# Decay products with 128 columns per batch, and the keys' decays in steps on ScalarE

**Profile.** How to read it: one execution, slowest core, us unless ns; L and a number is a source line. 1 busy time by engine, 2 the same in 40 slices (tenths; PEclk the granted TensorE clock), 3 DMA queues, 4 the chain that set the end, 5 groups by cost and what they waited for, 6 DMA issues and landing times.

```text
span 898.6 us, 15351 instructions
## 1 busy us (share of the span) xinstructions
PE 842.1 (94%) x4956; PEld 689.4 (77%) x4956; DVE 670.3 (75%) x1328; ACT 499.6 (56%) x1324; POOL 542.4 (60%) x544
## 2 busy tenths in 40 slices
PE   3699999999999999999999999999999967889986
PEld 3688888888888888888888888888878843555554
DVE  7636878677777777786878687867787779888973
ACT  2545665666655756565656566656665525444431
POOL 0446867767676757675858676676776716443320
PEclk9899999999999999999999999999999999999998
DMA  7501011111100110111010101100100000000000
GB/s 249 145 29 47 13 48 27 38 32 36 36 25 24 36 36 24 31 41 36 13 48 24 36 13 48 44 28 24 25 24 24 1 1 1 1 24 13 13 24 23
DMA packets 26782, 31.67 MB, mean 35 GB/s; under 512 B 2624, under 2 KB 15168, under 8 KB 26704
## 3 DMA queue, kind: packets, MB, share of 16 engines
q1 hardware_dynamic: 26704, 30.70, 11.4%
HBM read 28.59 MB, written 2.10 MB: 34 GB/s over the span
## 4 chain that ended last, share of the span: by engine, by line
PE 80%; DVE 9%; issue 5%; POOL 3%; ACT 2%; DMA 0%; SPq 0%; POOLq 0%; DVEq 0%; ACTq 0%
PE bank L546 6%; PE bank L544 6%; PE bank L545 6%; PE bank L611 6%; PE bank L612 6%; PE bank L601 6%; PE bank L586 6%; PE bank L574 6%; PE bank L505 4%; PE bank L507 3%; PE bank L506 3%; PE bank L555 3%; PE bank L563 3%; PE bank L595 3%; PE bank L533 2%
## 5 line engine op out<-in xcount | busy, mean ns | idle before, releaser
L1602 POOL TENSOR_TENSOR qr<-qs,cst 128x512 f32<-128x512 f32 x64 | 83.1, 1298 | 152.9 <-ACT qs L951 152.9
L544 PE MATMUL bank<-wq_hi,hT_hi 128*128 128x512 f32 x256 | 110.3, 431 | 0.0
L959 ACT ACTIVATE eq<-qs,qmx 128x128 f32<-128x128 f32 x256 | 99.7, 398 | 13.9 <-DVE qmx L1273 13.9
L951 ACT ACTIVATE qs<-bank 128x512 f32<-128x512 f32 x64 | 38.2, 598 | 122.7 <-PE bank L546 122.7
L611 PE MATMUL bank<-wo_hi,oF 128*128 128x512 f32 x256 | 104.1, 407 | 0.7 <-ACT oF L984 0.7
L1273 DVE TENSOR_REDUCE qmx<-qs 128x4 f32<-128x512 f32 x64 | 43.8, 685 | 77.6 <-ACT qs L951 77.6
L546 PE MATMUL bank<-wq_hi,hT_lo 128*128 128x512 f32 x256 | 101.5, 397 | 0.0
L545 PE MATMUL bank<-wq_lo,hT_hi 128*128 128x512 f32 x256 | 100.6, 393 | 0.0
L612 PE MATMUL bank<-wo_lo,oF 128*128 128x512 f32 x256 | 100.5, 393 | 0.0
L505 PE MATMUL bank<-wkv_hi,hT_hi 128*128 128x256 f32 x256 | 87.5, 342 | 8.2 <-ACT v L900 3.5
L1595 POOL TENSOR_TENSOR qswap<-qs,cst 128x256 f32<-128x256 f32 x128 | 91.6, 738 | 0.0
(11 more groups left out here) (187 smaller groups left out, 2360.5 us busy)
## 6 DMA issues: line engine op xcount, KB each, us to landing
raw<-in_Wq SPq DMA_DIRECT2D x32, 256.0 KB, 2.8
raw<-in_Wo SPq DMA_DIRECT2D x32, 256.0 KB, 2.7
xs<-in_x SPq DMA_DIRECT2D x8, 256.0 KB, 4.4
raw<-in_Wk SPq DMA_DIRECT2D x16, 128.0 KB, 2.3
raw<-in_Wv SPq DMA_DIRECT2D x16, 128.0 KB, 2.9
ctx_sb<-in_ctxT SPq DMA_DIRECT2D x4, 512.0 KB, 6.9
out_x<-fin SPq DMA_DIRECT2D x8, 256.0 KB, 2.0
raw<-in_AT SPq DMA_DIRECT2D x4, 256.0 KB, 2.7
```

Of the source, the lines that this page charges most:

```text
L544: pe.matmul(Qp[:, :], hi[c], wq_hi[k % 2][:, c, :], start=(c == 0), stop=False)
L959: op = act.activation(eq[:, g, :], qs[:, g, :], ACT.Exp, bias=qmx[:, g:g + 1], accum_out=qsm[:, g:g + 1])
```

**Timings so far.**

| what | value |
| --- | --- |
| median of 3 runs | 900.18 us (900.05 to 901.62) |
| the profiled execution, its own time | 900.8 us |
| its span in the trace | 898.6 us |
| granted clock of TensorE, mean | 0.986 of full speed |
| TensorE busy (products) | 842.1 us, 94% |
| VectorE busy | 670.3 us, 75% |
| GpSimd busy | 542.4 us, 60% |
| ScalarE busy | 499.6 us, 56% |
| chain of work that ended last, share of TensorE | 80% |

**Computes.**

```python
k = hidden_states @ Wk                # 8 key heads, 32 query heads, D = 128; x is 8 batches of 128 tokens
gs = log_sigmoid(k) / 16.0            # the gates are made from the keys
qs, ks = softmax(q), softmax(k)
def step(S, x):                       # o_lin: a scan over the tokens t
    q_t, k_t, v_t, g_t = x
    S = S * exp(g_t)[..., None] + k_t[..., None] * v_t[..., None, :]
    return (S, einsum('bhk,bhkv->bhv', q_t, S))
o_ = 0.5 * sliding_window_attn(rope(q), rope(k), v) + 0.5 * o_lin
```

**Change tried.** The decay products have 128 columns per batch, for the queries' exponents alone; the four batches of a quad lie side by side in the bank and follow one another without a wait between them. The columns of the block middles, whose own exponent is zero, carry the distance from one middle to the next instead. ScalarE makes three exponentials per quad from the bank: the queries' decays, the steps between middles, and, with the sign turned, the keys' decays within their own block. VectorE sets the middle columns of the two decay tiles to one and multiplies the keys with the decays of their own block. The keys as seen from the later query blocks are then made on ScalarE, batch by batch: three copies, each of the columns before it scaled by one step, each waiting for the one before. They stand behind the queries' exponentials of the step, and those of a quad's first batch ahead of them one step later. Besides, the second key-value weight piece is prepared one step earlier, the keys' and values' copies stand ahead of the gates' copy, the keys' sum and the gates' place on VectorE are in the step with w = 1, and on GpSimd the last part of the keys' rotation and the keys' normalisation each stand one step later.

```diff
-            units.append(("kv", k + 2, 0, 8 * k + 7))
-            units.append(("kv", k + 2, 1, 8 * k + 8))
+            units += [("kv", k + 2, 0, 8 * k + 7), ("kv", k + 2, 1, 8 * k + 7)]
...
     ab[:, :] = (upto - upto[:, mid]) / GATE_NORM
+    for i in range(1, NB):
+        ab[:, MID[i]] = (upto[:, MID[i]] - upto[:, MID[i - 1]]) / GATE_NORM
...
-        def decays(m, y):
-            if y == 0:
-                pe.wait_ge(glo_ok, m + 1)
-                pe.wait_ge(ksT_ok, m + 1)
-            else:
-                pe.wait_ge(dec_ok, HALF * m + y)
...
-            pe.matmul(Kp[:, 0:P + LT], g_hi[:, y, :], ab[:, :], start=True, stop=False)
-            pe.matmul(Kp[:, 0:P + LT], g_lo[:, y, :], ab[:, :], start=False, stop=True).then_inc(dec_ps, 1)
+        def decays(m):
+            pe.wait_ge(glo_ok, m + 1)
+            pe.wait_ge(ksT_ok, m + 1)
...
+            for y in range(HALF):
+                pe.matmul(Kp[:, y * P:(y + 1) * P], g_hi[:, y, :], ab[:, :], start=True, stop=False)
+                mm = pe.matmul(Kp[:, y * P:(y + 1) * P], g_lo[:, y, :], ab[:, :], start=False, stop=True)
+            mm.then_inc(dec_ps, 1)
...
         def linear_scores(n):
             b = n % B
-            if n % HALF == 0:
-                pe.wait_ge(kd_ok, n // HALF + 1)
+            pe.wait_ge(kd_ok, n + 1)
...
-            act.activation(dec[:, HALF * (m % 2) + y, :], Kp[:, 0:P + LT], ACT.Exp).then_inc(dec_ok, 1)
+        def exp_dec(m):
...
+            act.activation(dq[:, of:of + HALF, :], turned, ACT.Exp).then_inc(dq_ok, 1)
...
+            act.activation(step[:, of:of + HALF, :], turned[:, :, MID[1]::BLK], ACT.Exp).then_inc(step_ok, 1)
...
+            act.activation(dk[:, :, :], turned, ACT.Exp, scale=-1.0).then_inc(dk_ok, 1)
+
+        def step_keys(n):
+            b = n % B
+            if n % HALF == 0:
+                act.wait_ge(step_ok, n // HALF + 1)
+                act.wait_ge(kd_own, n // HALF + 1)
+            if n >= B:
+                act.wait_ge(l_ps, n - B + 1)
+            for i in range(1, NB):
+                if i > 1:
+                    act.wait_ge(kd_steps, 2 * n + i - 1)
+                act.activation(kd[:, b, LO[i]:LO[i] + BLK * i], kd[:, b, LO[i - 1]:LO[i]], ACT.Copy,
+                               scale=step[:, b, i - 1:i]).then_inc(kd_steps if i < NB - 1 else kd_ok, 1)
...
+            if w == 1 and steps(n, 1):
+                step_keys(n - 1)
             if steps(n, 0):
                 exp_q(n)
+            if w and steps(n, 0):
+                step_keys(n)
             if units:
                 hi(units[0])
...
         def decay_k(m):
...
+            dve.memset(dq[:, of:of + HALF, mids], 1.0).then_inc(ones_in, 1)
+            dve.wait_ge(dk_ok, m + 1)
+            dve.memset(dk[:, :, mids], 1.0).then_inc(ones_in, 1)
...
             for i in range(NB):
-                to = dec[:, of:of + HALF, P + LO[i]:P + LO[i] + LW[i]]
-                op = dve.tensor_tensor(to, ksT[:, :, 0:LW[i]], to, ALU.mult)
-            op.then_inc(kd_ok, 1)
+                at_i = LO[i] + BLK * i
+                op = dve.tensor_tensor(kd[:, of:of + HALF, at_i:at_i + BLK], ksT[:, :, BLK * i:BLK * (i + 1)],
+                                       dk[:, :, BLK * i:BLK * (i + 1)], ALU.mult)
+            op.then_inc(kd_own, 1)
...
             if steps(n, 0):
                 rotate_q(n)
-            if w == 0:
-                m = quad(n, 4)
-                if m is not None and m >= 1:
-                    rotate_k_add(m)
             if steps(n, 0):
                 normalise_q(n)
-            if w == 1:
-                m = quad(n, 3)
+            if w == 2:
+                m = quad(n, 2)
                 if m is not None and m >= 1:
                     normalise_k(m)
...
+            if w == 1:
+                m = quad(n, 3)
+                if m is not None and m >= 1:
+                    rotate_k_add(m)
```

More of the change, by code:

```diff
@@ L46 @@
 K_AB = K_ML + HID
-K_ALL = K_AB + P + LT
+K_ALL = K_AB + P
+MID = [BLK * i + BLK // 2 - 1 for i in range(NB)]
 def constants():
@@ L63, in constants @@
     mid = BLK * (t // BLK) + BLK // 2 - 1
[L64 to L68, removed]
+    ab = c[:, K_AB:K_AB + P]
+    ab[:, :] = (upto - upto[:, mid]) / GATE_NORM
+    for i in range(1, NB):
+        ab[:, MID[i]] = (upto[:, MID[i]] - upto[:, MID[i - 1]]) / GATE_NORM
     row = t % BLK
@@ L163, in program @@
     xs = sb("xs", [P, B, HID])
-    dec = sb("dec", [P, B, P + LT])
+    dq = sb("dq", [P, B, P])
+    kd = sb("kd", [P, B, LT])
     krT = sb("krT", [P, B, WIN + P])
@@ L186, in program @@
     cst = sb("cst", [P, K_AB])
-    ab = sb("ab", [P, P + LT], F32R)
+    ab = sb("ab", [P, P], F32R)
+    dk = sb("dk", [P, HALF, P])
+    step = sb("step", [P, B, NB - 1])
     cs = sb("cs", [P, R_ALL])
@@ L322, in program @@
     dec_ps = sem("dec_ps")
-    dec_ok = sem("dec_ok")
+    dq_ok = sem("dq_ok")
+    dk_ok = sem("dk_ok")
+    step_ok = sem("step_ok")
+    ones_in = sem("ones_in")
+    kd_own = sem("kd_own")
+    kd_steps = sem("kd_steps")
     kd_ok = sem("kd_ok")
@@ L463, in _ @@
         sp.dma_start(cst[:, K_COS:K_AB], consts[:, K_COS:K_AB]).then_inc(consts_in, 16)
-        sp.dma_start(dec[:, B - 1, :], consts[:, K_AB:K_ALL]).then_inc(sums_in, 16)
+        sp.dma_start(kd[:, B - 1, 0:P], consts[:, K_AB:K_ALL]).then_inc(sums_in, 16)
         load(4)
@@ L497, in project_kv @@
                 if pair == 0 and m >= 2:
-                    pe.wait_ge(dec_ok, HALF * (m - 1))
+                    pe.wait_ge(dk_ok, m - 1)
                 if pair == 1 or m == 1:
@@ L523, in transpose_ks @@
             mm.then_inc(ksT_ps, 1)
-        def decays(m, y):
-            if y == 0:
-                pe.wait_ge(glo_ok, m + 1)
-                pe.wait_ge(ksT_ok, m + 1)
-            else:
-                pe.wait_ge(dec_ok, HALF * m + y)
-            if m == 0 and y == 0:
+        def decays(m):
+            pe.wait_ge(glo_ok, m + 1)
+            pe.wait_ge(ksT_ok, m + 1)
+            if m == 0:
                 pe.wait_ge(ab_ok, 1)
-            pe.matmul(Kp[:, 0:P + LT], g_hi[:, y, :], ab[:, :], start=True, stop=False)
-            pe.matmul(Kp[:, 0:P + LT], g_lo[:, y, :], ab[:, :], start=False, stop=True).then_inc(dec_ps, 1)
+            for y in range(HALF):
+                pe.matmul(Kp[:, y * P:(y + 1) * P], g_hi[:, y, :], ab[:, :], start=True, stop=False)
+                mm = pe.matmul(Kp[:, y * P:(y + 1) * P], g_lo[:, y, :], ab[:, :], start=False, stop=True)
+            mm.then_inc(dec_ps, 1)
         def project_q(n, part):
@@ L585, in linear_scores @@
             for i in range(NB):
-                mm = pe.matmul(Lp[:, i * P:(i + 1) * P], dec[:, b, P + LO[i]:P + LO[i] + P], qdT[:, i, :],
+                mm = pe.matmul(Lp[:, i * P:(i + 1) * P], kd[:, b, LO[i]:LO[i] + P], qdT[:, i, :],
                                start=True, stop=True)
@@ L680, in _ @@
             w = n % HALF
-            m_kv, m_turn, m_dec = quad(n, 8 - w), quad(n, 1), quad(n, 0)
+            m_kv, m_turn = quad(n, 8 - w), quad(n, 1)
             if m_kv is not None and m_kv < 2:
@@ L685, in _ @@
                 project_q(n, 0)
-            if w == 0 and m_dec is not None:
-                decays(m_dec, 1)
             if w == 3 and m_turn is not None:
@@ L707, in _ @@
                 project_o(n - 3)
-            if w == 0 and m_dec is not None:
-                decays(m_dec, 2)
             if w == 3 and m_turn is not None:
@@ L727, in _ @@
                 project_kv(m_kv, w - 1, 1)
-            if w == 0 and m_dec is not None:
-                decays(m_dec, 3)
             if steps(n, 1):
@@ L732, in _ @@
             if w == 3 and m_turn is not None:
-                decays(m_turn, 0)
+                decays(m_turn)
         def xtranspose(t):
@@ L773, in tokens @@
             else:
-                pe.wait_ge(dec_ok, N)
+                pe.wait_ge(dk_ok, NQ)
             for c in range(C):
@@ L922, in gate_hi @@
             if m:
-                act.wait_ge(dec_ps, HALF * m)
+                act.wait_ge(dec_ps, m)
             act.activation(g_hi[:, :, :], gate[:, :, :], ACT.Copy).then_inc(ghi_ok, 1)
@@ L936, in copy_ksT @@
             if m:
-                act.wait_ge(kd_ok, m)
+                act.wait_ge(kd_own, m)
             act.activation(ksT[:, :, :], Kp[:, :].rearrange("p (y s) -> p y s", y=HALF), ACT.Copy).then_inc(ksT_ok, 1)
-        def exp_dec(m, y):
-            act.wait_ge(dec_ps, HALF * m + y + 1)
+        def exp_dec(m):
+            turned = Kp[:, :].rearrange("p (y s) -> p y s", y=HALF)
+            of = HALF * (m % 2)
+            act.wait_ge(dec_ps, m + 1)
             if m >= 2:
-                act.wait_ge(l_ps, HALF * (m - 1))
-            act.activation(dec[:, HALF * (m % 2) + y, :], Kp[:, 0:P + LT], ACT.Exp).then_inc(dec_ok, 1)
+                act.wait_ge(qdT_ok, HALF * (m - 1))
+            act.activation(dq[:, of:of + HALF, :], turned, ACT.Exp).then_inc(dq_ok, 1)
+            if m >= 2:
```

(52 more changed lines are left out.)

**Outcome.** Slower: a run takes 1.9% more time than it did.

The kernel after takes 917.57 us (median of 4 runs, 916.3 to 918.95); the kernel before took 900.39 us beside it. The ratio is 1.0188 (95% interval 1.0175 to 1.0202): the change costs 17 us. The profiled execution took 916.3 us, its span is 914.5 us at a mean granted clock of 0.983.

A forecast was written before the change was run, and what follows sets the result against it. The prediction took TensorE, busy for 94% of the span, to bound the kernel. It summed 900 minus 12 (decay products) plus 5 (ScalarE's delay) plus 1 (later query copy) to about 894 us, range 884 to 907.

The forecast's parts named there:

- what the change takes out of TensorE's queue is gained: Decay products on TensorE, busy 94% of the span: about 0.8 us saved per quad, 12 us over 16 quads.
- The price of a product with 128 columns: Decay products on TensorE: eight would take about the 1.05 us of eight plain-type passes of 128 columns.
- The way to the other side: Decay products at 0.26 us each, two plain passes: loss of 0.3 us per quad, about 908 us; slower given 0.30.
- ScalarE pays: Key steps, 1.2 to 1.4 us a chain, delay the turned keys' copy; decay products wait 0.3 us per quad, 5 us.
- The 1 us for a later query copy: Query copy coming later: may give back another 1 to 2 us; entered in the sum as plus 1.
- VectorE's work hardly changes: VectorE's work under the change: hardly different, with no term in the sum.
- the moves on GpSimd: Keys' rotation taken from in front of the queries' normalisation, keeping that chain behind TensorE; no separate size given.
- the slack of the turned keys: Turning step: the turned keys' copy ended at 301.85, needed at 302.81, 0.96 us to spare before the key-step chain.

**Why the prediction was wrong.**

The prediction was 894 us (884 to 907), faster; the kernel after takes 917.57 us in place of 900.39.

The main cause of the 17 us is a new wait of TensorE in the step with w = 2, the third of the four steps that share keys (a quad): it waits for ScalarE to copy keys and values out of their bank, 21.6 us in all in place of 3.5 us. The copies overwrite the keys that the gates are made from and wait for the gates, which VectorE now makes later for two reasons, and neither has to do with the narrow products. First, the keys' sum was put ahead of the gates (0.76 us); putting the gates first again brings the kernel to 902.55 us. Second, GpSimd's last addition of the keys' rotation was put beside VectorE's two weight pieces; putting it one step earlier brings the kernel to 898.33 us. With the gates first and the addition one step earlier, the wait is back at 3.2 us and the kernel takes 889.68 us. That rotation's move alone, made in the kernel before, costs 21 us.

The two engines hold each other up: beside the addition the two weight pieces took 2.42 us in place of 1.35 us, and the addition 1.72 us in place of 1.29 us. The three alone would take 1.35 + 1.29 = 2.64 us one after another; together they filled 2.42 us, 328.40 to 330.82, so little was done at once. They took turns: the first piece took 0.74 us, then the addition ended, at 330.28, and the second piece, begun at 329.07, took 1.75 us and ended at 330.82. The Trainium skill, page "SBUF — State Buffer", section "SBUF: two separate sides", says that VectorE, when it works with two inputs from SBUF (the on-chip memory), and GpSimd, when it reads SBUF, need the same pair of ports, and that the one that starts first holds it for a whole instruction while the other is blocked. The trace agrees: what the pair took is near the sum of the durations (2.42 against 2.64 us) and not the longer of the two (1.35 us).

Point by point:

- That what the change takes out of TensorE's queue is gained, unless another engine then comes late: right, 12 us put and about 10 seen. The first and the last step of a quad (w = 0 and w = 3), where the decay products were and are, together got 0.64 us shorter per quad, about 10 us in 16 quads. With the new wait removed the kernel lands 11 us below the kernel before (889.68 against 900.87 us).
- The price of a product with 128 columns, put at that of a pass of the plain type, 0.13 us: near. Eight took 0.92 us, 0.11 us each. It was partly luck, as no row had this type with 128 columns, and the 1.05 us read for eight plain passes runs to the modelled end of the last one; from start to start (344.60 to 345.41 in the kernel before) they took 0.81 us. The way to the other side that the prediction named, 0.26 us each, did not happen (by its own terms it gave 910 us and not 908); the kernel got slower in another way.
- "ScalarE pays": right in kind, too large in size. The chain of key steps took 1.11 us (1.2 to 1.4 had been put), and the copy of the turned keys lost its slack of 0.96 us. With two of three key steps left out the last step of a quad (w = 3) got 0.14 us shorter, where 0.3 us per quad had been put. With them left out TensorE's new wait stayed (21.1 us), so it does not come from ScalarE's key steps.
- The 1 us for a later query copy had no row behind it. With the gates first and the addition one step earlier, the steps with w = 1 and w = 2 have their old lengths (11.43 and 11.44 us against 11.42 and 11.46), so nothing of it is seen.
- "VectorE's work hardly changes", with the moves on GpSimd counted as nothing but a help to the queries' chain: this is the step that failed. Both were put at nothing or nearly so in the sum, and they cost 18 us of TensorE's waiting (21.6 against 3.5 us). VectorE's busy time did not grow (668.5 us against 670.3 us), but its order did, and its order was what mattered: counted from ScalarE's copy of the queries, the gates began 1.88 us later. The moves on GpSimd were read for GpSimd's own chain alone; what stands beside them on VectorE was not looked at.
- The rows that would have told it were in the trace before: the copies of keys and values ended 0.06 us before TensorE used the bank, with ScalarE's copy of the gates ahead of them idle for 2.45 us until VectorE had made these. The prediction looked at the slack of the turned keys alone. That TensorE hardly waited for the copies did not mean that they came early; it was a chain of VectorE, ScalarE and TensorE with almost none.

The sum by steps: 1.48 us more in the step with w = 2 in 14 quads are 20.7 us; 0.64 us less in the other steps of each quad give back about 10 us; a later step with w = 2, without projections of keys and values, in which the late gates hold up ScalarE's copy of the turned queries, takes 12.94 in place of 9.55 us, 3.4 us more. Together about 14 of the 16 us by which the spans differ. The rest lies behind the loop, where TensorE's granted clock was 0.81 to 0.84 on average in three stretches of 10 us, between its levels of 1.2 and 2.4 GHz, and in one stretch before (0.83); TensorE had been busy for 7.3 of the 10 us ahead of them, at full clock. The cause of this rest stays open.

**What to carry to other kernels.**

When a queue is full, its waits say nothing of how near the other engines are; list for each transfer to it when the source was ready and when it was used (here 0.06 us apart), and ask of each move of a change what then stands ahead of that source. An operation that is moved to idle time of GpSimd has to be held against what VectorE does in the same microseconds, not against GpSimd's own load: 1.07 us of delay came from an addition of 1.29 us. Here it did not have to be kept away from all of VectorE's work, only from work that TensorE waits for: one step earlier the addition slowed VectorE's products of keys and decays from 0.98 to 2.08 us, and TensorE's step there kept its length. Where a change of several parts loses, undo the moves beside its core one by one; here the change without the two moves gained 11 us, and they hid it.

**What was not expected of the hardware.**

Of VectorE and GpSimd, working at once, both slowed: VectorE's weight pieces from 848 to 1097 ns (query weights) and from 998 to 1235 ns (output weights) on average, GpSimd's addition from 1334 to 1698 ns, by nothing but the place of that addition, one step earlier or not. And a product of the decays' type (fp32r) with 128 columns costs about what one of 256 columns does, from start to start: 0.11 us (350.19 to 350.30 in the kernel after) against 0.12 us (329.05 to 329.17 in the kernel before, key and value projections); 448 columns cost 0.20 us (352.49 to 352.69 in the kernel before).
